# Extra full-width matmuls into an unread PSUM bank in the waits of a twelve-part decoder kernel

**Profile.** The page is one execution under the profiler, slowest core; times in us unless marked ns, Lnnn a source line. Parts: engine busy times, 40 slices in busy tenths (PEclk is TensorE's granted clock), DMA queues, the critical chain, the costliest instruction groups (busy, mean ns, idle before and its releaser), DMA issues. The chain is left out here.

```text
span 1932.0 us, 20771 instructions
## 1 busy us (share of the span) xinstructions
PE 1533.5 (79%) x6779; PEld 981.2 (51%) x6779; DVE 1240.5 (64%) x2558; ACT 909.6 (47%) x1617; POOL 541.3 (28%) x410
## 2 busy tenths in 40 slices
PE   3887599986988888887954997978696967699767
PEld 2443477762444444456842554766474755344433
DVE  4664699983677777745555554746676967666344
ACT  2665477772333333332322563435565756266422
POOL 2221233310233333322222231314243422422110
PEclk8899599995999999997756897968887978699769
DMA  6000111101222232200012000002010100200000
GB/s 199 17 1 1 66 35 43 34 1 39 60 67 67 67 72 67 67 20 4 1 44 49 17 1 7 1 4 73 11 44 12 33 1 1 66 1 1 1 1 11
DMA packets 28560, 63.09 MB, mean 33 GB/s; under 512 B 6667, under 2 KB 9125, under 8 KB 27941
## 3 DMA queue, kind: packets, MB, share of 16 engines
q1 hardware_dynamic: 28021, 60.59, 11.6%
q10 hardware_dynamic: 432, 1.18, 0.3%
HBM read 26.62 MB, written 0.52 MB: 14 GB/s over the span
## 5 line engine op out<-in xcount | busy, mean ns | idle before, releaser
L1153 DVE TENSOR_REDUCE neg_max<-bank 128x1 f32<-128x512 f32 (+3 forms) x384 | 215.5, 617 | 142.7 <-PE bank L1056 89.8
L1217 ACT ACTIVATE probs<-bank 128x512 f32<-128x512 f32 (+3 forms) x384 | 192.4, 544 | 116.4 <-PE bank L1087 76.0
L1730 PE MATMUL bank<-operands,KS 128*128 128x512 f32 x768 | 224.5, 402 | 12.7 <-DVE operands L1770 12.6
L1770 DVE TENSOR_TENSOR operands<-att_feat,operands 128x512 fp32r<-128x512 f32 x256 | 223.8, 874 | 0.4
L1780 DVE TENSOR_TENSOR att_feat<-att_feat,bank 128x512 f32<-128x512 f32 x256 | 175.3, 685 | 50.5 <-ACT att_feat L1754 40.6
L1713 PE MATMUL bank<-QM,KS 128*128 128x512 f32 x512 | 206.6, 407 | 0.0
L1056 PE MATMUL bank<-KS,QM 96*128 96x512 f32 (+3 forms) x384 | 161.9, 472 | 43.4 <-ACT KS L1207 36.4
L1039 POOL TENSOR_SCALAR KS<-att_feat,consts 96x512 fp32r<-96x512 f32 x72 | 111.3, 1560 | 295.8 <-PE bank L1087 152.1
L1730 PEld LDWEIGHTS bank<-operands,KS 128*128 128x128 f32 x768 | 140.4, 188 | 57.7 <-DVE operands L1770 29.0
L1087 PE MATMUL bank<-QM,KS 128*128 128x512 f32 (+3 forms) x384 | 148.0, 419 | 24.3 <-ACT QM L1198 22.1
L1742 ACT CAST operands<-att_feat 128x512 fp32r<-128x512 f32 x256 | 156.8, 612 | 9.4 <-DVE att_feat L1780 9.4
(11 more groups left out here) (299 smaller groups left out, 2878.5 us busy)
## 6 DMA issues: line engine op xcount, KB each, us to landing
probs<-in_experts SPq DMA_DIRECT2D x32, 512.0 KB, 3.4
KS<-operands SPq DMA_DIRECT2D x96, 128.0 KB, 2.4
att_feat<-operands SPq DMA_DIRECT2D x63, 128.0 KB, 2.9
sel<-operands SPq DMA_DIRECT2D x48, 128.0 KB, 2.4
QM<-operands SPq DMA_DIRECT2D x24, 128.0 KB, 2.4
gate_parts<-operands SPq DMA_DIRECT2D x24, 128.0 KB, 2.4
weights<-in_weights SPq DMA_DIRECT2D x1, 2560.0 KB, 16.4
weights<-in_weights SPq DMA_DIRECT2D x1, 1992.0 KB, 8.1
```

The source lines that it names most:

```text
L1153: ins = dve.tensor_reduce(o, bank[:, MX_BANKS[n % NX], 0:keys], X_AXIS, ALU.max, negate=True)
L1217: act.activation(probs[:, kt % 2, j, lo:S], bank[:, ST_BANKS[m % NS], lo:S], ACT.Exp, scale=scale).then_inc(*exp_done.up())
L1730: ins = pe.matmul(bank[:, 6 + hf, :], weight_part(n, w)[:, fs], h_part[:, m % 4, x, :].bitcast(F32R), start=False, stop=(n == first + expe ...
L1770: dve.tensor_tensor(h_part[:, i % 4, 1, :].bitcast(F32R), h_buf[:, i % 3, :], h_part[:, i % 4, 0, :], ALU.subtract).then_inc(*lo_ok.up())
```

**Starting point.**

- Time, 3 runs: 1936.77, 1938.4, 1951.3 us; median 1938.4 us
- Span of the profiled execution: 1932.0 us, 20,771 instructions
- TensorE matmul busy: 1533.5 us (79%), 6,779 instructions
- VectorE busy: 1240.5 us (64%)
- ScalarE busy: 909.6 us (47%)
- GpSimd busy: 541.3 us (28%)

**Computes.**

```python
x = _layernorm(x + _L0_attn_ref(x, ...))     # 16 heads of 8
x = _layernorm(x + _L0_xattn_ref(ctx, x, ...))  # memory: strided convolution and shift
x = _layernorm(x + _L0_ffn_ref(x, ...))      # 16 experts, top 4
x = _layernorm(x + _L1_attn_ref(x, ...))     # 16 heads of 64, rotary, bilinear
x = _layernorm(x + _L1_xattn_ref(x, ctx, ...))  # cross-attention, 16 heads
x = _layernorm(x + _L1_ffn_ref(x, ...))      # ternary weights, quantised activations
x = _layernorm(x + _L2_attn_ref(x, ...))     # causal, rotary
x = _layernorm(x + _L2_xattn_ref(x, ctx, ...))  # cross-attention, 16 heads
x = _layernorm(x + _L2_ffn_ref(x, ...))      # 4 layers of 4 experts, top 2
x = _layernorm(x + _L3_attn_ref(x, ...))     # rotary
x = _layernorm(x + _L3_xattn_ref(x, ctx, ...))  # cross-attention, 1 head
x = _layernorm(x + _L3_ffn_ref(x, ...))      # 16 gated experts, top 2, and a shared one
```

**Modification.** A helper `keep_clock(pe, n, to)` issues `n` matmuls of a 128 x 128 bf16 identity with 512 columns of a constant table read as bf16, into a whole PSUM bank that nothing reads at that time. Calls of it are put into TensorE's program ahead of waits and at ends of stages: norm (7 ahead of each half's transposes, 3 behind them, 8 ahead of each half of a second norm), attention (24 ahead of the first maxima, 1 behind each of the 16 steps, 4 and 4 around their transposes), cross-attention (12), routing (6 in one of them, 16, 14), memory (8) and ternary (16, 12, 2). Nothing is removed, and no semaphore is added.

```diff
--- before.py
+++ after.py
@@ -361,6 +361,13 @@
 
     layer_loads = []
 
+    warm_stream = K("l1_cos").bitcast(BF16).rearrange("p (n two) -> p n two", two=2)[:, :, 1]
+
+    def keep_clock(pe, n, to):
+
+        for _ in range(n):
+            pe.matmul(bank[:, to, :], identb[:, :], warm_stream, start=True, stop=True, skip_group_check=True)
+
 
     def norm_stage(terms=None, bias=None, residual_scale=None, norm=True, hat=None, store=False, plus=None,
                    keep=False):
@@ -405,11 +412,14 @@
                                     ins = pe.matmul(to, tile, w, start=(n == 0), stop=(n == len(terms) - 1))
                         ins.then_inc(*y_done.up())
                     for hf in range(2 if not store else 0):
+                        keep_clock(pe, 7, 7)
                         pe.wait_ge(*x_done.at(hf + 1))
                         for q in range(QT):
                             ins = pe.transpose(bank[:, 2 + hf, q * P:(q + 1) * P], x_tok[:, hf * QT + q, :], ident)
                         ins.then_inc(*xt_done.up())
+                    keep_clock(pe, 3 if hat is None else 0, 7)
                 for hf in range(2 if hat is not None else 0):
+                    keep_clock(pe, 8, 7)
                     pe.wait_ge(*hat_done.at(hf + 1))
                     for q in range(QT):
                         ins = pe.transpose(bank[:, 4 + hf, q * P:(q + 1) * P], sum_tok[:, hf * QT + q, :], ident)
@@ -1119,9 +1129,13 @@
                         ins = pe.transpose(bank[:, MISC, q * P:(q + 1) * P], o_tok[:, b, q, :], ident)
                     ins.then_inc(*fl_done.up())
 
+                keep_clock(pe, 24, PVB)
                 for i in range(NG):
                     max_step(0, i)
+                    keep_clock(pe, 1, PVB)
+                keep_clock(pe, 4, PVB)
                 turn_maxima(0)
+                keep_clock(pe, 4, PVB)
                 for u in range(NU):
                     for n in range(NG):
                         scores(u, n)
@@ -1316,6 +1330,7 @@
                 for hf in range(2):
                     pe.matmul(bank[:, 6 + hf, :], wq, x_feat[:, hf * HF:(hf + 1) * HF], start=True, stop=True
                               ).then_inc(*kq.up())
+                keep_clock(pe, 12, 0)
                 pe.wait_ge(*q_ready.at(2))
                 pe.wait_ge(*kbd_done.at(1))
                 pe.wait_ge(*v_ok.at(1))
@@ -1518,7 +1533,7 @@
             def _(pe):
                 weights_here(pe)
                 if distance:
-
+                    keep_clock(pe, 6, 7)
                     pe.wait_ge(*kk_done.at(1))
                     pe.matmul(bank[:, 2, 0:16], ones128, kk_sq, start=True, stop=True).then_inc(*kk_ok.up())
                 for t in range(NT):
@@ -1526,10 +1541,12 @@
                         ins = pe.matmul(bank[:, 0, t * 16:t * 16 + E], operand[:, t * P:(t + 1) * P], w,
                                         start=(n == 0), stop=(n == len(terms) - 1))
                 ins.then_inc(*l_done.up())
+                keep_clock(pe, 16, 7)
                 pe.wait_ge(*g_done.at(1))
                 for t in range(NT):
                     ins = pe.transpose(bank[0:16, 4 + t // QT, (t % QT) * P:(t % QT + 1) * P], gates[:, t, :], ident)
                 ins.then_inc(*gt_done.up())
+                keep_clock(pe, 14, 7)
 
             @block.vector
             def _(dve):
@@ -1953,9 +1971,11 @@
 
             @block.tensor
             def _(pe):
+                keep_clock(pe, 16, 7)
                 pe.wait_ge(*wt_in.at(1))
                 pe.transpose(bank[:, 0, 0:P], tern_f[:, :], ident).then_inc(*wt_done.up())
                 for hf in range(2):
+                    keep_clock(pe, 12 if hf == 0 else 2, 7)
                     pe.wait_ge(*tq_done.at(hf + 1))
                     for q in range(QT):
                         ins = pe.transpose(bank[:, 1 + hf, q * P:(q + 1) * P], sum_tok[:, hf * QT + q, :], ident)
```

**After the run.** Run time went down by 2.6%.

The changed kernel took 1892.3 us (median of 4 executions, 1888.8 to 1899.3) where the kernel before took 1939.1 us (median of 4): a ratio of 0.9735, 95% interval 0.9688 to 0.9782. The quotient of the two medians is 0.9759, inside that interval. A second set of four gave 1892.8 us (1881.5 to 1901.8) and 0.9760 (0.9709 to 0.9812).

A forecast was written before the change was run, and what follows sets the result against it. TensorE idles in chain stages at half clock and carries it into the dense stage behind. Gains of 25, 27 and 20 us sum to 72; two thirds, 48 us, gives 1890 us, 8 in 10 between 1858 and 1925.

The forecast's parts named there:

- Experts and routings: Six routings get about 2 us on logits and gate transposes, five expert stages about 3 us at their start: 27 us.
- the 15 of that term: Five expert stages behind the routings get back about 3 us each at their start.
- Norms: Fifteen norms get 0.5 us on each of two transpose sets, about 1 us on the product before: 25 us together.
- the mean of 2.8 us: Mean TensorE wait in a norm, 59.7/21, against seven fillers estimated at 3.0 us at half clock or 1.5 at full.
- Projections, attentions, cross-attentions: Three attentions start faster by about 3 us, three projections and three cross-attentions by about 2 us each: 20 us.
- its three terms: Attentions: three at about 3 us; projections: three at about 2 us; cross-attentions: three at about 2 us.
- that last term: Three cross-attentions start faster by about 2 us each.
- a sum of 72 us: Whole kernel, if the clock is up: 25 us in norms, 27 in routings and experts, 20 in attentions, projections and cross-attentions.
- a reserve of 24 us: Only two thirds of 72 us taken, as the clock will not be up in every norm and overshoots cost some.
- The way to the other side: Clock stays half through norms and routings: 30 halves cost 0.4 us, six routings 4 us, ending 1975 us; slower chance 0.07.

**Why the prediction's total was right and its parts were not.**

**The cause.** The change made the kernel 46.8 us faster by the medians (1939.1 to 1892.3 us, ratio 0.9735) because full-width matmuls in TensorE's idle time hold its granted clock up (mean 0.857 before, 0.924 after), and the dense stages that follow begin at full clock: in the first 3 us of the five expert stages and the gated one it was 0.50 or 0.51 before and 1.00 after. The same fillers with 16 columns instead of 512, in the same places, gave a ratio of 1.0013 at a mean clock of 0.854: no gain. The Trainium skill, TensorE: Matmul & The Clock Gate, "Part 1: The HAM clock gate", says that "the default state is throttled, and activity releases the throttle". The traces agree as far as the means of 0.857 and 0.924 go; in one routing sixteen 16-column fillers, 0.57 us of work in all, left the clock at 0.50.

**Experts and routings: forecast 27 us, measured 20 in the profile.** I had said that the routings' fillers fit their waits, save about 2 us each on logits and gate transposes, and start the expert stages 3 us sooner. The five expert stages took 13.8 us less in the profile, close to the 15 of that term, and the gated stage 1.9 us. With the fillers of the routings alone the kernel was already faster by 15.0 us in the medians (1941.6 to 1926.7, ratio 0.9909). In the routings themselves 4.1 us came back in all, not 12, over 3 of them in one of the six. With the fillers of the norms alone, and none in the routings, the routings took 77.8 us in all, less than the 81.0 of the whole change: where the norms hand over the clock, the routings' own fillers cost more inside the routings than they give. Part of the reason is seen in the timeline of the changed kernel (start, length, engine, line, instruction): the sixteen fillers begin at half clock and end after the gates are ready.

```profile
1371.48 5.24 PE L369 MATMUL bank<-consts,identb 128*128 128x512 bf16 x15 [0.25 <-issue]
...
1375.36 0.18 DVE L1595 TENSOR_REDUCE gate_sum<-gates 128x8 f32<-128x32 f32 x1
...
1376.56 1.03 PE L1547 MATMUL bank<-consts,gates 128*16 128x128 f32 x8
1377.43 3.32 PE L369 MATMUL bank<-consts,identb 128*128 128x512 bf16 x14
```

The gates end at 1375.54 and their transposes start 1.0 us later, but take 1.03 us where, in the same routing of the kernel before, they took 1.88:

```profile
1395.23 1.88 PE L1531 MATMUL bank<-consts,gates 128*16 128x128 f32 x8 [4.36 <-DVE gate_sum L1578]
```

The two nearly cancel (13.3 us before, 13.1 after for this routing).

**Norms: forecast 25 us, measured 1.0 in the profile. This is the step that failed.** I had given each of fifteen norms 0.5 us on each of two sets of transposes and 1 us on the product before them. The timeline of one norm after shows the product, the fillers and the two transposes:

```profile
1168.39 3.75 PE L412 MATMUL bank<-weights,att_feat 128*128 128x128 f32 x16 [1.08 <-PEq L1029]
...
1172.37 2.14 PE L369 MATMUL bank<-consts,identb 128*128 128x512 bf16 x6 [0.22 <-issue]
...
1174.35 0.66 PE L418 MATMUL bank<-consts,x_tok 128*128 128x128 f32 x4
1174.84 1.74 PE L369 MATMUL bank<-consts,identb 128*128 128x512 bf16 x7
...
1178.08 0.66 PE L418 MATMUL bank<-consts,x_tok 128*128 128x128 f32 x4 [1.49 <-DVE x_tok L445]
```

and the same norm of the kernel before:

```profile
1182.24 3.75 PE L405 MATMUL bank<-weights,att_feat 128*128 128x128 f32 x16 [1.08 <-PEq L1019]
...
1188.19 1.12 PE L410 MATMUL bank<-consts,x_tok 128*128 128x128 f32 x4 [2.20 <-DVE x_tok L435]
...
1191.92 1.11 PE L410 MATMUL bank<-consts,x_tok 128*128 128x128 f32 x4 [2.61 <-DVE x_tok L435]
```

The product comes ahead of all fillers of its stage and takes 3.75 us in both; among all norms only one product became shorter by more than half a microsecond (1.94 to 1.06 us, behind the memory stage). The first transposes became shorter, but VectorE goes from one half to the next without waiting for them. Only the last transposes are on the path, and they give 0.4 us in this norm (11.7 us before, 11.3 after). And the three norms between the four expert layers became longer: they only add, so their waits before the first two transposes were 0.8 and 0.4 us, not the mean of 2.8 us against which I had set the seven fillers. That mean is of the waits behind a normalisation; the six waits of these three norms end with another instruction of VectorE (L447), come to 3.5 us in all, and were not in it. In one of them the transposes' two halves started like this before, and like this after:

```profile
1378.12 0.66 PE L410 MATMUL bank<-consts,x_tok 128*128 128x128 f32 x4 [0.78 <-DVE x_tok L447]
...
1379.15 0.66 PE L410 MATMUL bank<-consts,x_tok 128*128 128x128 f32 x4 [0.38 <-DVE x_tok L447]
```

```profile
1357.11 1.52 PE L369 MATMUL bank<-consts,identb 128*128 128x512 bf16 x6
1358.46 0.60 PE L418 MATMUL bank<-consts,x_tok 128*128 128x128 f32 x4
1358.90 1.75 PE L369 MATMUL bank<-consts,identb 128*128 128x512 bf16 x7
1360.49 0.60 PE L418 MATMUL bank<-consts,x_tok 128*128 128x128 f32 x4
```

2.9 us from the start of the stage's first matmul (1376.27) to the second transposes became 4.5 us (from 1355.97). Even at full clock seven fillers are 1.5 us and over. ScalarE's square root of the norm behind stands in its program after the copy of these transposes, so it came 1.4 us later; the last transposes gave 0.45 us back, and these norms took 0.7 to 0.9 us more. In the norm behind the last of the expert layers the three fillers at the end ran at half clock (1.49 us) and the stage took about 0.6 us more. The short memory stage lost 1.3 us in the same way: its eight fillers at half clock take 3.35 us.

**Projections, attentions, cross-attentions: forecast 20 us (its three terms are 9, 6 and 6, which is 21), measured 13 in the first profile.** Projections gave 6.3 us as forecast, the attentions 6.9 us instead of 9, the cross-attentions nothing there instead of 6. The size of that last term is where the second miss lies: the two 16-head cross-attentions are not a little faster or slower, each takes about 90 us or over 100, and what differs is the granted clock (0.80 and more, or 0.72 and less). The kernel before took 107.8 us for the first one. With the fillers of the norms alone it took 90.7 us, and that kernel was 34 us faster (ratio 0.9823) although its norms had gained only 3.6 us. With only the attentions' fillers it took 92.3 us as well, and with only the routings' 111.9, so these profiles, one of each kernel, do not show which fillers make it short, or that any do. Of the two profiles of the whole change, one has the first long (108.1 us) and one the second (106.4 us). The causal attention has such a spread too: 125.6 us before, 138.8 and 138.9 in two kernels without fillers at its start, 121.4 to 122.0 in every one with full-width ones.

**The total.** The forecast was two thirds of a sum of 72 us, 48 us. Measured are 46.8 us by the medians. The stages of the first profile give 20 us for experts and routings, 13 for projections and attentions, 1 for the norms and 2.6 for the wide attention, which I had not counted, less 1.3 in the memory stage: about 35 us. The other 12 us of the medians are not located by these profiles. In each of the two profiles of the whole change one of the two cross-attentions was long; by my estimate from the two lengths an execution with both short would be some 17 us faster still, and the fastest ones (1881.5 and 1885.5 us in the second set) are 14 to 19 us under the profiled ones. The direction was right, and so was the clock that is handed on to the dense stage behind; the gain inside the norms was not there. That the total came within 1.2 us is luck: 24 us were missing in the norms, 8 in the routings and 6 in the cross-attentions; against them stood a reserve of 24 us, taken because the clock might stay low and fillers overshoot, and the 12 us that are not located.

**The way to the other side.** I had named the fillers overshooting at a clock that stays low, and a kernel of 1975 us. At low clock they overshot in the memory stage, at the end of one norm and partly in the routings; in the three norms that only add they overshot at full clock. It was a few us in all.

**What stays open.** Without the 12 fillers inside each cross-attention, all else as in the change, the kernel took 1882.0 us with four executions within 2.7 us. With them eight executions lay between 1881.5 and 1901.8 us. The four of the kernel with the norms' fillers alone, which has none inside cross-attention either, lay within 6.6 us. So with fillers in all norms the wide spread came only together with those 12; four executions each point to them, and how they do it is not shown. What decides whether a 16-head cross-attention or the causal attention runs long is not shown either. With fillers only in the three norms ahead of the cross-attentions, the ratio was 0.9946 (1919.2 to 1937.0 us), with both cross-attentions at 90.7 us and the causal attention at 138.9; but the causal attention took 138.8 us with the routings' fillers alone too. The gains of the places do not add: by the ratios the routings alone gave 17.6 us, the attentions alone 13.4 and the norms alone 34, together 65, where the whole change gave 51 and 47 in its two sets, and 57 without the 12 fillers.

**What to carry to other kernels.**

Look for what a low clock costs in the dense stage behind an idle one, not in the idle one: a chain of another engine's steps gives back only TensorE work that ends last in it. Size fillers to the wait of each place and at the clock that holds there, not to a mean of waits: the one used here left out the stages whose waits were short. Time several executions before adding more fillers: without one set of them the ratio here was 0.9705 instead of 0.9735 and 0.9760, and the spread of the executions 3 us (four) instead of 20 (eight). Where one kernel has stages of two lengths, one profile of each variant does not show which fillers gained what.

**What was not expected of the hardware.**

- The same matmuls and transposes (466 or so, 480 with the fillers) of a 16-head cross-attention took 88.4 to 92.3 us at a mean granted clock of 0.80 to 0.85, or 102.6 to 111.9 us at 0.64 to 0.72, between executions of one kernel too. TensorE was busy for 85 to 90% of the stage in the short ones and 89 to 92% in the long ones.
- In one routing the sixteen fillers of 16 columns took 0.57 us together and the clock stayed at 0.50; in the same routing the full-width ones were busy for 5.24 us and the clock rose from 0.53 (1368 to 1372 us) to 1.00 (1376 to 1380 us).
- Twelve full-width fillers at the start of each cross-attention went with a slower kernel: ratios 0.9735 and 0.9760 with them, 0.9705 (0.9679 to 0.9730, four executions) without.
